# Graph attention layers: one-hots ahead of the copy of the gathered scores on ScalarE

## What was changed

The copy of the gathered scores, with its two waits, leaves `take_in` and becomes a function of its own, `pack`, called after `one_hots` of the same batch. The same instructions run in either kernel.

```diff
                         last = nc.scalar.copy(split[:, u % 2, :, lo:lo + G], t["split_row"][0:1, k, span(b * G, G)].unsqueeze(1).to_broadcast([1, H, G]))
                     last.then_inc(s["splits"], 1)
+
+                def pack(it, u):
+
+                    b = it * U + u
                     act.wait_ge(gathered[u], it * 16 * G + 16 * G)
                     freed(act, s["turned"], b - 1)
                     nc.scalar.copy(turned[:, u % 2, :, 0:G], rows[:, u, :, V].rearrange("p g h -> p h g")).then_inc(s["packed"], 1)
...
                     if exists(b + 3):
                         take_in(*ahead(it, u, 3))
                         one_hots(*ahead(it, u, 3))
+                        pack(*ahead(it, u, 3))
 
                 take_in(0, 0)
                 one_hots(0, 0)
+                pack(0, 0)
                 take_ends(0, 0)
                 take_in(0, 1)
                 one_hots(0, 1)
+                pack(0, 1)
                 exponentials(0, 0)
                 take_ends(0, 1)
                 take_in(0, 2)
                 one_hots(0, 2)
+                pack(0, 2)
                 batches(act, batch, U)
```

## The program it belongs to

```python
# layer 2: softmax over all edges and self loops
h_src = h[src]
scores = einsum('ehd,hd->eh', leaky_relu(h_src), a_src) + einsum('ehd,hd->eh', leaky_relu(h[dst]), a_dst)
w = softmax(scores, axis=0)
out = segment_sum(h_src * w[:, :, None], dst, num_segments=n)
...
# layer 3: softmax per destination
e = leaky_relu(a_src[src] + a_dst[dst], 0.2)
e_max = segment_max(e, dst, num_segments=N)
e_exp = exp(e - e_max[dst])
denom = segment_sum(e_exp, dst, num_segments=N)
msg = h[src] * (e_exp / (denom[dst] + 1e-16))[:, :, None]
out = segment_sum(msg, dst, num_segments=N)
```

## The kernel as it stood

| | |
|---|---|
| median of 3 runs | 6363.52 us |
| profiled execution: time, span | 6360.82 us, 6359.0 us |
| busy: TensorE, VectorE, ScalarE, GpSimd | 65%, 62%, 32%, 59% |
| gathers of both attention layers (L963) x1664 | 1596.7 us busy, 544.9 us idle before them |
| one-hots, first pass (L991) x1664 | 508.0 us busy |
| TensorE, VectorE, ScalarE, GpSimd busy from 5400 to 5600 us (layer 3) | 147.78, 185.97, 140.43, 146.74 us |

### Profiler output for the unedited kernel

The page is one execution under the profiler, slowest core; times in us unless marked ns, Lnnn a source line. Parts: engine busy times, 40 slices in busy tenths (PEclk is TensorE's granted clock), DMA queues, the critical chain, the costliest instruction groups (busy, mean ns, idle before and its releaser), DMA issues. The chain is left out here.

```text
span 6359.0 us, 88176 instructions
## 1 busy us (share of the span) xinstructions
PE 4158.8 (65%) x13609; PEld 2650.1 (42%) x13610; DVE 3951.9 (62%) x13629; ACT 2031.7 (32%) x5887; POOL 3773.2 (59%) x3386
## 2 busy tenths in 40 slices
PE   1645454555509999789888854666666257777774
PEld 0544444444404444333333333444444135555553
DVE  2444444444452222466666677888888879999998
ACT  0322222222202222100000024555555157666663
POOL 2488888888820000377777724777777027777773
PEclk9877777777759999855555567787888587777777
DMA  5767676766673444333333322444444135555553
GB/s 188 167 103 106 103 106 103 106 105 103 103 210 132 145 145 145 124 101 101 101 101 101 101 59 86 112 111 111 111 112 111 54 96 161 157 156 157 161 156 113
DMA packets 492510, 766.84 MB, mean 121 GB/s; under 512 B 69206, under 2 KB 383980, under 8 KB 492262
## 3 DMA queue, kind: packets, MB, share of 16 engines
q0 software_dynamic: 240736, 445.53, 33.1%
q1 hardware_dynamic: 251606, 319.83, 15.6%
HBM read 505.58 MB, written 265.39 MB: 121 GB/s over the span
## 5 line engine op out<-in xcount | busy, mean ns | idle before, releaser
L963 POOL DMA_INDIRECT a_rows<-head_table,a_index x1664 | 1596.7, 960 | 544.9 <-issue 379.3
L732 POOL DMA_INDIRECT sums<-e_sums,e_index x832 | 1309.7, 1574 | 420.4 <-DMA sums<-e_sums,e_index 170.8
L801 POOL DMA_INDIRECT e_rows<-msg_table,e_index x832 | 828.9, 996 | 1088.5 <-DVE e_index L812 836.2
L1286 PE MATMUL a_psum<-a_rows,a_S 128*128 128x272 f32 (+1 forms) x3328 | 1195.9, 518 | 78.1 <-DVE agg L1181 75.9
L864 PE MATMUL e_psum<-e_rows,e_S 128*128 128x256 f32 x1664 | 948.2, 680 | 148.9 <-DMA e_rows<-msg_table,e_index 98.2
L1286 PEld LDWEIGHTS a_psum<-a_rows,a_S 128*128 128x128 f32 x3328 | 806.5, 258 | 290.9 <-DVE agg L1181 122.8
L694 PE MATMUL e_psm<-e_M,e_S 128*128 128x128 f32 x1664 | 384.3, 424 | 758.9 <-DVE e_unused L671 758.9
L1181 DVE TENSOR_TENSOR agg<-agg,a_psum 128x128 f32 (+2 forms) x3328 | 801.1, 284 | 98.8 <-PE a_psum L1286 66.1
L864 PEld LDWEIGHTS e_psum<-e_rows,e_S 128*128 128x128 f32 x1664 | 402.0, 298 | 695.1 <-DMA e_rows<-msg_table,e_index 348.6
L694 PEld LDWEIGHTS e_psm<-e_M,e_S 128*128 128x128 f32 x1664 | 357.0, 326 | 799.4 <-issue 773.1
L608 PE MATMUL n_pm<-agg,n_hT 128*128 128x512 f32 x1568 | 687.3, 596 | 0.0
(11 more groups left out here) (208 smaller groups left out, 5487.6 us busy)
## 6 DMA issues: line engine op xcount, KB each, us to landing
msg_table<-n_msg SPq DMA_DIRECT2D x49, 2048.0 KB, 7.5
e_srow<-src_step SPq DMA_DIRECT2D x104, 512.0 KB
a_loc_row<-loc_step SPq DMA_DIRECT2D x104, 512.0 KB
a_rows<-head_table,a_index POOLq DMA_INDIRECT x1664
sums<-n_zero SPq DMA_DIRECT2D x4, 6400.0 KB, 41.1
f_part<-sums SPq DMA_DIRECT2D x28, 896.0 KB
sums<-e_sums,e_index POOLq DMA_INDIRECT x832
e_rows<-msg_table,e_index POOLq DMA_INDIRECT x832, 2.7
```

The costliest lines, as they stand in the source:

```text
L732: nc.gpsimd.indirect_dma_start(t["sums"][k][:, :], bass.IndirectOffsetOnAxis(ap=index[:, u, g:g + 1], axis=0), sums[:, u, g, :], None, com ...
L801: nc.gpsimd.indirect_dma_start(rows[:, u, g, :], None, t["msg_table"][:, :], bass.IndirectOffsetOnAxis(ap=index[:, u, g:g + 1], axis=0)).t ...
L963: nc.gpsimd.indirect_dma_start(rows[:, u, g, 0:F + H], None, t["head_table"][:, :], bass.IndirectOffsetOnAxis(ap=index[:, u, g:g + 1], axi ...
L1286: nc.tensor.matmul(p_sum[g % 4][:, 0:WL], S[:, u, g, :], rows[:, u, g, 0:WL], start=True, stop=True).then_inc(s["sum_done"], 1)
```

## Timing with the edit

Run time stayed within half a per cent, up by 0.17%.

The changed kernel takes 6374.44 us, median of 20 runs (6371.54 to 6388.5), against 6365.26 us (6359.55 to 6369.39, 20 runs): a ratio of 1.0017, 95% interval 1.001 to 1.0024. It is slower by about 9 us. The profiled execution has a span of 6372.4 us against 6359.0 us.

What follows compares the result with a forecast made beforehand. GpSimd's back-to-back gathers were taken to pace layer 2, nearly full VectorE and GpSimd layer 3. Gains of 6 us (layer 3) and 3 us (layer 2) less 1 us for the late copy gave 8 us less: 6355 us, range 6334 to 6372.

Steps and rivals of the forecast that it cites:

- the one-hots fill ScalarE's wait, and late exponentials go: Layer 3: one-hots run while ScalarE awaits gathered rows, so VectorE stops waiting for late exponentials; about 6 us gained.
- the late copy was weighed once, where it meets the transpose, at 1 us: Layer 3: the later copy makes some batches late by about a tenth, mostly absorbed by VectorE's queue; 1 us taken off.
- 0.17 us to spare at the transpose: Layer 3: one-hots and copy would end at 5566.88, and TensorE starts the transpose at 5567.05.
- 3 us gained in layer 2: Layer 2: of VectorE's 16.3 us waiting for exponentials in 700 us, little comes through; 3 us gained.
- its gathers set the pace: Layer 2: GpSimd issues gathers back to back, about 10.1 us a batch of eight, and they go on at their own pace.
- the strongest way to the other side: Layer 3: late copy holds transpose, sums and gather buffers, 0.3 us in 104 batches; 6386 us; slower by over 0.2%: 0.11.
- The 20 us that were said to be possible: Layer 3: cutting the link between late landings, exponentials and sums could save 0.2 us a batch, some 20 us.

## Looking back

### Why the prediction was wrong

The kernel was forecast at 6355 us, 8 us faster, in a range up to 6372 us. It took 6374.44 us, 9 us slower than before.

Some words for what follows. The copy is ScalarE's copy of the gathered scores, which TensorE then transposes; the change put it behind the one-hots of its batch. The ends are the last values of VectorE's scans: TensorE turns them, ScalarE copies them, and VectorE's join scan needs them. The take-in is ScalarE's copies of the fields of the next batch's edges. The scale product is the small product on TensorE, behind the first four sums of a batch, that gives the factor for the old sums; two kernels of the table below have it ahead of them.

**Right in kind, too small in size: the one-hots fill ScalarE's wait, and late exponentials go.** The gain was put at 6 us in layer 3. Read from the gaps of the trace (short ones included), VectorE's idle time ahead of the line that needs the exponentials fell there from 16.7 to 10.0 us, 6.7 us. In layer 2 it fell from 89.5 to 58.9 us. But what filling the wait is worth in layer 3 shows where the copy is not late: with the copy ahead of the last pass of the one-hots the layer went from 1073.6 to 1057.2 us, 16 us.

**Wrong step: the late copy was weighed once, where it meets the transpose, at 1 us.** It cost 27 us in layer 3: 1083.8 us with the copy behind the last one-hots, 1057.2 us with it 1.0 us earlier. The copy had been given 0.17 us to spare at the transpose; it was late 27 times, 20.2 us of TensorE's time in all. And it has a second meeting. ScalarE runs in order, and once the copy stands last, its own start hangs on what the previous copy released. In layer 3 of the changed kernel: copy, transpose, four sums, turn of the ends on TensorE, ends and take-in on ScalarE, one-hots, next copy. It is a closed ring. Its parts, taken as medians where little waits, are 0.28 for the copy, 0.14 to the transpose, 2.78 from there to the turn of the ends, 0.42 to the copies of the ends, 0.33 to the take-in, 5.98 to the end of the one-hots, less 0.09 of overlap: 9.84 us. With the median of all batches in place of the 2.78, 2.99 us, it is 10.05 us. A batch takes 10.0 to 10.5 us. With the copy ahead of the one-hots, those 5.5 us are not in this ring. With it behind them, every delay on TensorE in the ring that is longer than the slack is carried to the next copy.

The trace of the changed kernel shows one such turn. Timeline, layer 3: start us, us, instruction, and in brackets the idle time and what ended it; `...` stands for lines left out:

```profile
5984.82 0.28 ACT L987 COPY a_turned<-a_rows 128x64 f32<-128x64 f32 x1
...
5985.24 0.28 PE L1253 MATMUL a_bank_turn<-ident,a_turned 128*72 128x128 f32 x1 [1.17 <-ACT a_turned L987]
...
5986.07 3.23 PE L1294 MATMUL a_psum<-a_rows,a_S 128*128 128x264 f32 x8 [0.56 <-DVE agg L1189]
...
5989.23 0.59 PE L1299 MATMUL a_bank_a<-a_growth,a_S 1*128 1x8 f32 x2
...
5989.94 0.27 ACT L1021 ACTIVATE a_scale<-a_bank_a,ones 128x8 f32<-128x8 f32 x1 [2.35 <-PE a_bank_a L1299]
...
5990.55 0.20 ACT L1014 COPY a_first_down<-a_bank_join 1x72 f32<-1x72 f32 x1
...
5990.88 0.30 DVE L1091 TENSOR_TENSOR_SCAN a_join_up<-a_split_up,a_last_up 1x72 f32<-1x72 f32 x1 [1.05 <-ACT a_first_down L1014]
...
5991.09 2.44 ACT L995 ACTIVATE a_S<-col_no,a_stage 128x128 f32<-128x128 f32 x8
...
5996.55 0.28 ACT L987 COPY a_turned<-a_rows 128x64 f32<-128x64 f32 x1
...
5996.98 0.40 PE L1253 MATMUL a_bank_turn<-ident,a_turned 128*72 128x128 f32 x1 [0.69 <-ACT a_turned L987]
```

From one copy to the next it is 11.73 us. TensorE had waited 1.17 us for the copy; the ends came late, and VectorE, the fullest engine, waited 1.05 us for them; the next copy was late again.

**In the late batches the ring is long by TensorE's low clock.** The granted clock of that stretch, from the transpose to the turn of the ends, is in the first row below (columns: stretch, its length, PE busy, granted clock, DMA share, GB/s), and of the next batch in the second:

```profile
5985.20:5989.70 4.50, 3.91 (x11) 0.67 0.81 234
5997.00:6001.20 4.20, 4.20 (x13) 0.59 0.75 225
```

That is mostly the lower of its two levels, 1.2 GHz of 2.4, and the four sums take their longer time; in the first stretch TensorE also waited 0.56 us for VectorE before them. Over 96 batches of layer 3, worked out from the clock records and the starts of the transpose and of the turn of the ends:

| kernel | batches with the clock under 0.7 in this stretch | longest stretch | VectorE idle before the join scan, whole layer |
|---|---|---|---|
| before | 6% | 3.4 us | 0 |
| changed | 20% | 5.1 us | 11.2 us |
| changed in layer 3 alone | 18% | 5.1 us | 9.9 us |
| copy between the halves of the one-hots | 5% | 3.4 us | 0 |
| copy ahead of the last pass | 1% | 3.4 us | 1.0 us |
| early copy, scale product ahead of the sums | 30% | 4.6 us | 11.6 us |
| late copy, scale product ahead of the sums | 51% | 5.2 us | 50.3 us |

In the changed kernel the join scan was late in 10 of the 96 batches, and in those ten and no others the stretch took over 4 us, at a clock of 0.50 to 0.67; the rest took 3.0 us on average, as before. In all ten the transpose had itself stood 0.19 to 1.85 us behind the turn of the maxima, TensorE's instruction ahead of it, where 0.12 us is usual. So a slow stretch goes with a late copy: it follows 10 of the 28 transposes that were 0.07 us late or more (waits too short for the view are counted here) and none of the 68 that were on time. But the order is not that the late copy comes first. In eight of the ten the clock had already fallen some 2 to 3 us before the transpose, in the sums of the batch before, and in two of these the transpose was under 0.1 us late; in the other two, one of them shown above, it fell 1.5 us after it. And 18 late transposes, some by over 1.5 us, had no slow stretch behind them. Why the low level falls on these sums so much more often with the late copy was not isolated.

The low clock makes long stretches without the late copy too: with the copy early and the scale product ahead of the sums, 30% of them were low, and VectorE waited 11.6 us for the ends. Yet layer 3 took 1077.1 us, 3.5 us more than before. The same product ahead of the sums with the late copy took layer 3 from 1083.8 to 1142.1 us. The low clock supplies the delay, and the place of the copy makes it expensive.

**The main cause in layer 3, with its number.** The copy stood behind the last one-hots, in a ring with almost no slack. With it a mere 1.0 us earlier, ahead of the last pass, the kernel took 6352.35 us, 0.997 of the time before (0.9958 to 0.9982) where the changed kernel takes 1.0017 of it (1.001 to 1.0024), and layer 3 took 1057.2 us against 1083.8 us. So in layer 3 some 16 us gained stand against some 27 us lost, where 6 and 1 had been put down. What the layer lost against the kernel before is in the late batches: from weighing to weighing, the 12 batches of the changed kernel in which the join scan waited took 11.51 us, the others 10.39, and the batches before 10.42. Over 10.42 us the twelve are 13.0 us too long, the others 2.8 us too short, and the layer is 10.2 us longer. They are half of the 27 us; the other half is in the remaining batches, which took 10.39 us where those with the copy ahead of the last pass took 10.25, and what holds these was not isolated. Against the kernel before, the net loss of layer 3 is near the noise: changed in layer 3 alone, the kernel took 1.0007 of the time before (0.9998 to 1.0016). The new idle time of VectorE in the changed kernel's layer 3 is 11.2 us at the join scan and 2.2 us at the scan of the scores, against the 6.7 us won at the exponentials. In all, VectorE's idle time rose from 80.7 to 88.3 us, its busy time by 2.7 us, and the layer by 10.2 us.

**Also wrong: 3 us gained in layer 2.** With layer 2 alone changed the kernel took 1.001 (1.0001 to 1.0019) of the time before, some 7 us more. That its gathers set the pace held: the idle time before them stayed at 256 us. VectorE's trade was even: 30.6 us won at the exponentials, 20.1 us lost waiting for the transposed scores and 13.3 us for the ends, its idle time 136.1 and 136.6 us. But the 832 gathers took 806.8 us of GpSimd in place of 801.4 us, and 810.0 us with layer 2 alone changed. When the gathers pace a layer, their own length is the cost, and moving other work moved it. That is no rule for every order: with the late copy and the scale product ahead of the sums the gathers took 801.5 us.

**Half right: the strongest way to the other side.** It named a late transpose that holds the sums and the gather buffers, 0.3 us a batch in layer 3, 31 us. GpSimd's waits for the sums did rise there, first before, then in the changed kernel:

```profile
POOL a_rows L963 <- PE a_psum L1286: 81.8, 201, 1.2
```

```profile
POOL a_rows L963 <- PE a_psum L1294: 97.9, 228, 1.8
```

But the lateness came in a few episodes (eight in those 96 batches) and not in each batch, and the net loss of the layer was about a third of that size. With the copy ahead of the last pass GpSimd's waits for the sums fell to 66.1 us as the waits for the ends went: both belong to the same late batches, and which of the two sets their length was not separated. The 20 us that were said to be possible, if late landings and late exponentials feed each other, are nearly there, 16 us in layer 3 with the one-hots in the wait and the copy ahead of their last pass; that the links named are what gave them was not tried. The copy behind the first half of the one-hots gave 1066.1 us, in a trace 10 us above that kernel's median; the two kernels' ratios (0.997 and 0.9978) have overlapping intervals, and which place is better is not settled.

### What to carry to other kernels

When work is moved ahead of an instruction on an in-order engine, follow that instruction's result round until it comes back to the same engine, add the parts of this ring, and compare the sum with the period of the loop. Here 0.17 us to spare at one meeting was a ring at its limit, and TensorE, whose clock changes between two levels, used up that slack in 10 of 96 batches. Put the moved work so that about a microsecond is left: here the passes but the last filled the wait as well as all of them, and the place of the copy ahead of or behind the last pass alone made the difference between 0.997 and 1.0017 of the time before.

### What the runs showed of the hardware

The gathers of layer 2 take 0.95 us as a rule, and some take 1.0 to 1.6 us. Of the 129 that took over 1.0 us with layer 2 alone changed, 67% overlapped VectorE's scaling of the old sums (an elementwise product of two operands in SBUF), and 2 to 4% of the others did, by whether a brief touch counts. In the kernel before it was 70% of 82, and 5 to 9% of the others. All the rest of the long ones, 33% and 30%, overlapped VectorE's short copy of the next indices (8% and 10% of the others). That these two lengthen the gather is likely from this, and was not tried by itself. The Trainium skill, page "SBUF — State Buffer", section "Who interferes with whom", says that a VectorE instruction with two SBUF inputs contends with a GpSimd instruction that reads SBUF. The gathers take their indices from SBUF, and for the scaling the trace agrees so far; the long gathers beside the index copy, which has one input, that sentence does not explain.

A small change in the order of instructions moved TensorE's granted clock. From 5240 to 6240 us, in layer 3, it was 0.78 in the kernel before and in the changed one. With a product of 0.4 us moved ahead of four sums it was 0.70 in the kernel with the late copy, and 0.77 in the one with the early copy.
